# The key parts of attention's first three batches turned into a bank of their own, and other places for gate, up, h, u and turn stages in the tables of layers 0 and 1

## The chip, the cores and the metric

The kernel runs on one core of one Trainium2 chip. The metric is the device time of one execution in microseconds (us). The engines are PE (TensorE), DVE (VectorE), ACT (ScalarE), POOL (GpSimd) and SP (SyncE); the first four compute here, and SP starts most of the transfers.

## What is computed

Four layers, one after the other, on x of 8 sequences ("batches" b = 0 to 7) x 512 tokens x 256 channels. Each batch is handled as 4 tiles of 128 tokens. Cut to what matters:

```python
# layer 0: a gated recurrence, then a gated MLP; weights ternary, inputs of 8 bits
mx = layernorm(x) * (1 + sc_msa) + s_msa
i, f, g = bitlinear(mx, wi), sigmoid(bitlinear(mx, wf)), bitlinear(mx, wg)
o = rmsnorm(scan(silu(i) * (1 - f), f)) * silu(g)
x = x + g_msa * bitlinear(o, wo)
gate, up = split(bitlinear(layernorm(x) * (1 + sc_mlp) + s_mlp, wm1))    # 1024 each
x = x + g_mlp * bitlinear(silu(gate) * up, wm2)
# layer 1: a convolution with per-batch gates, a merge with the style, a feed-forward
h = merge([harmonics(pre(rmsnorm(x))), style]);  x = x + ffn_w2(gelu(ffn_w1(h)))
# layer 2: attention, 16 heads of 16 channels, with a row maximum taken first
q, k, v = rope(x @ wq), rope(x @ wk), x @ wv;  x = x + softmax(q k / 4) v @ wo  # and an MLP
# layer 3: a state-space scan and a feed-forward
```

## The kernel before, in words

After a setup of some 90 us (weights are quantised on the chip), layers 0 and 1 run from about 90 us to 856 us, and layers 2 and 3 from there to the end.

**Layers 0 and 1** are one software pipeline of about nine steps. Each engine has a table: `PE_TURN`, `ACT_TURN`, `DVE_TURN`, `POOL_TURN`. An entry is (stage, number, ahead): in step b the engine issues that stage for batch b + ahead if this batch exists. An engine issues its entries strictly in the table's order, and a semaphore holds an entry until its input is there and its output place is free. Everything queued behind a held entry on that engine waits as well. The notes below write "gate 6" for entry number 6 of stage gate, whatever its batch.

The stages that the change touches, with the line under which the profile shows them:

- `gate n` and `up n` (PE, L91, `k_psum<-k_t_wm,l_qT`): the two halves of layer 0's MLP for 512 columns, 2 matmuls each. All gates use PSUM bank 4 and all ups bank 5. `silu n` (ACT, L1214) reads gate n out of bank 4, so gate n+1 waits for silu n. `h n` (DVE, L1608) multiplies up n, out of bank 5, by it, so up n+1 waits for h n. `amaxh` (DVE, L1618), `hw` (DVE, L1612, and POOL, L1040), `ssqh` (ACT, L1151), `qsh` (DVE, L1484 to L1488) and `hq` (ACT, L1223, and PE) follow from h.
- `merge n` (PE, `k_psum<-l_w_merge,k_arena_b`, 4 matmuls): layer 1's merge of one tile into bank 3. DVE's `merge n` (L1743 and L1745) reads it, after DVE's `base n` (L1734), so PE's merge n+1 waits for DVE's merge n.
- `s 0` and `rinv 0` (DVE, L1727 to L1729 and L1700): row scales of 4 values that `base` and `merge` need.
- `u n` (DVE, L1546): one tile of layer 0's recurrence output of the next batch. `ssqu n` (ACT, L1151) sums its squares, and POOL's `sgn` (L1007) goes on with it.
- `f1 n` (PE, `k_psum<-k_arena_b,l_w_f`, 4 matmuls of 128x512 in pairs) and `f2 n` (PE, L1468): layer 1's feed-forward, in banks 6, 7 and others; f1 0 is independent of the MLP above.
- `xn` (ACT, L1248), `turn n` (PE, L97, `k_psum<-k_ident,l_xn`) and `xT n` (ACT, L1255): layer 1's input, normalised, turned over and copied. `proj n` (PE, L91, `k_t_ifg`; ACT, L1181 to L1183): layer 0's projections of batch b+2 (on PE) or b+1 (on ACT). `fi 0` (PE, L97) is the first entry of the next step. `pre 0` (PE) uses what xT 0 and xT 1 copied.

**Attention** has one order for all engines (`TURN`). Of each of its 8 batches e and 4 tiles n, DVE splits the turned q and k into bfloat16 parts (`split`, L2284 to L2288), PE turns the query parts (`qturn n`) and the key parts (`kturn n`), 8 transposes each (L97, `k_psum<-l_identb,l_part`), and ACT copies each out of PSUM (L2036). Both kinds go through bank 0, so each of them waits for ACT's copy of the one before. Batch 0's share of this stands beside the last steps of layers 0 and 1.

Of the kernel before, what the change touches and what calls it, by code (L numbers as in the profile page):

```python
# [78 lines left out]
def tok(t):  # L79
    return slice(t * P, (t + 1) * P)  # L80
# [52 lines left out]
def setup(nc, io, main, mean, ident, mod0, arena_a, arena_b, arena_c, x_res, x_loaded):  # L133
# [466 lines left out]
    ("o", 2, 1), ("gate", 3, 0), ("up", 2, 0), ("merge", 0, -1), ("gate", 4, 0), ("up", 3, 0), ("o", 3, 1), ("setup", 0, 46), ("gate", 5, 0),  # L600
# [6 lines left out]
    ("proj", 3, 2), ("pre", 0, 0))  # L607
DVE_TURN = (
# [1159 lines left out]
PRE = 3 * HD  # L1768
# [70 lines left out]
def attention(nc, io, ident, nT, mods, mod2, mod3, prep3, arena_a, arena_b, arena_c, x_res, psum, front):  # L1839
# [70 lines left out]
    def turn_bank(e, n):  # L1910
        return n + (6 if e else 4)

    def qk_bank(e):
        return 6 if e else 4
# [74 lines left out]
    def act(act, items, final=None):  # L1989
        for stage, n, e in items:  # L1990
# [27 lines left out]
            elif stage == "turn":  # L2018
                act.wait_ge(turned.sem, turned.at(e, n + 1))
                act.activation(xT[:, n, :], psum[:, turn_bank(e, n), :], ACT.Identity, scale=scale1[:, n, e:e + 1],  # L2020
                               bias=shift1[:, n, e:e + 1]).then_inc(xT_ready.sem, 1)
            elif stage == "qkv":
                act.wait_ge(qkv_ready.sem, qkv_ready.at(e, n + 1))
                if n == 0 and e >= 2:
                    act.wait_ge(pv_ready.sem, pv_ready.at(e - 2, NG * T))
                elif n == 0:
                    act.wait_ge((values_cleared, ones_ready)[e], 1 + e * HEADS // 2)
                values = v[e % 2][:, n, 0:HEADS * VSTEP].rearrange("p (h c) -> p h c", c=VSTEP)[:, :, 0:HD]
                act.activation(values, psum[:, v_bank(e), 0:D].rearrange("p (h d) -> p h d", h=HEADS), ACT.Copy).then_inc(v_ready.sem, 1)
            elif stage in ("qturn", "kturn"):  # L2030

                i = 0 if stage == "qturn" else 1
                if n == 0 and e:
                    act.wait_ge(dup_loaded.sem, dup_loaded.at(e, 0))
                act.wait_ge(qk_turned.sem, qk_turned.at(e, 2 * n + i + 1))
                act.activation(early[0:2 * PRE, i, :, tok(n)], bf(0)[0:2 * PRE, :].rearrange("p (h n) -> p h n", h=8),  # L2036
                               ACT.Copy).then_inc(early_ready.sem, 1)
# [3 lines left out]
    def pe(pe, items, final=None):  # L2041
        for stage, n, e in items:
# [105 lines left out]
            elif stage in ("qturn", "kturn"):  # L2148

                i = 0 if stage == "qturn" else 1  # L2150
                if i:
                    pe.wait_ge(early_ready.sem, early_ready.at(e, 2 * n + 1))
                else:
                    pe.wait_ge(parts_ready.sem, parts_ready.at(e, n + 1))
                    if n:
                        pe.wait_ge(early_ready.sem, early_ready.at(e, 2 * n))
                    elif e:
# [3 lines left out]
                for h in range(HEADS // 2):  # L2161
                    last = turn(nc, bf(0)[0:2 * PRE, tok(h)], part[:, i, 2 * h:2 * h + 2, :, :].rearrange("p h a d -> p (h a d)"), identb[:])
                last.then_inc(qk_turned.sem, 1)
# [614 lines left out]
```

## Time and profile before

| | |
|---|---|
| device time, 3 runs | 1952.10, 1957.49, 1957.84 us; median 1957.49 |
| the execution that was profiled | 1953.37 us, of which the span from first to last instruction is 1951.6 us |
| PE busy | 1715.5 us, 88% of the span |
| DVE busy | 1312.7 us, 67% |
| ACT busy | 1112.6 us, 57% |
| POOL busy | 611.0 us, 31% |
| share of the last chain of work | PE 41%, DVE 8%, ACT 6% |

A row of a timeline gives the start, the busy time, the engine, the line, the operation, what it writes and reads, the shape and the number of instructions in the row. In square brackets stands how long the engine had been idle before it and who ended that. A row of waits gives who waited for whom, the sum, how often, and the longest.

### The profile page before, as it was taken

What the parts mean: (1) busy time and instruction counts of PE and PEld (TensorE: products, weight loads), DVE (VectorE), ACT (ScalarE), POOL (GpSimd) and SP (SyncE); (2) the same over time, 40 slices, a digit from 0 to 9 for tenths busy, and PEclk for the clock granted to TensorE, in tenths of its full rate; (3) what the DMA queues carried; (4) which work ended last, traced back from release to release, by engine and by line L of the source; (5) the groups of instructions that cost most, each with busy time, mean ns of one, the idle gap of its engine ahead of it and who ended that gap; (6) DMA issues with size and microseconds to landing.
All of it is one profiled execution on the core that took longest, in us unless ns stands there. A gap on an engine that the chain in (4) does not pass through costs nothing.

```text
span 1951.6 us, 25700 instructions
## 1 busy us (share of the span) xinstructions
PE 1715.5 (88%) x8463; PEld 1015.6 (52%) x8463; DVE 1312.7 (67%) x2873; ACT 1112.6 (57%) x2118; POOL 611.0 (31%) x880
## 2 busy tenths in 40 slices
PE   2365576999989999988999999999999998999998
PEld 1144344667557657552445454544445444676766
DVE  5756877887876665577868686767686734656550
ACT  6644667878768763344675757565757564222221
POOL 0145655856645633610101010100001002334332
PEclk9755788989999999998999999999999999999999
DMA  9450000000000002303120303030303005000000
GB/s 375 123 167 1 24 6 20 20 1 20 15 1 14 20 4 67 66 18 68 26 47 11 61 2 71 2 68 5 68 5 68 5 3 152 3 11 22 12 22 22
DMA packets 94422, 83.57 MB, mean 43 GB/s; under 512 B 9881, under 2 KB 87842, under 8 KB 94034
## 3 DMA queue, kind: packets, MB, share of 16 engines
q1 hardware_dynamic: 94192, 81.91, 15.3%
q8 instruction: 68, 1.11, 0.2%
q14 instruction: 64, 0.52, 0.1%
q10 hardware_dynamic: 98, 0.03, 0.0%
HBM read 51.26 MB, written 5.09 MB: 29 GB/s over the span
## 4 chain that ended last, share of the span: by engine, by line
PE 41%; DVE 8%; ACT 6%; issue 1%; POOL 1%; POOLq 0%; DVEq 0%; ACTq 0%
PE k_psum L91 13%; PE k_psum L2536 6%; PE k_psum L2062 5%; PE k_psum L2123 5%; PE k_psum L2176 5%; PE k_psum L2053 4%; PE k_psum L97 3%; DVE l_small L2212 2%; ACT l_prob L2001 2%; ACT L2001 1%; ACT L2017 1%; ACT l_gu L2017 1%; DVE l_xn L2285 1%; DVE l_small L2199 1%; DVE l_xn L2287 1%
## 5 line engine op out<-in xcount | busy, mean ns | idle before, releaser
L2212 DVE TENSOR_REDUCE l_small<-k_psum 128x1 f32<-128x512 f32 x512 | 328.8, 684 | 124.6 <-PE k_psum L2176 121.7
L2001 ACT ACTIVATE l_prob<-k_psum 128x512 f32<-128x512 f32 x512 | 286.4, 596 | 196.6 <-PE k_psum L2053 193.4
L1985 POOL TENSOR_TENSOR k_x_res<-k_x_res,k_arena_a 128x256 f32<-128x256 f32 x32 | 23.3, 727 | 418.8 <-DVE k_arena_a L2256 418.8
L2062 PE MATMUL k_psum<-l_prob,l_v 128*32 128x512 f32 x1024 | 138.1, 612 | 0.2
L2123 PE MATMUL k_psum<-k_arena_a,l_gu 128*128 128x256 f32 x512 | 135.5, 393 | 0.7 <-ACT l_gu L2017 0.7
L91 PE MATMUL k_psum<-l_turned_over,k_arena_a 128*128 128x512 f32 x256 | 120.8, 596 | 4.2 <-ACT l_gu L2017 4.2
L91 PE MATMUL k_psum<-k_arena_b,l_w_f 128*128 128x512 f32 x256 | 123.9, 612 | 0.0
L1468 PE MATMUL k_psum<-l_w_f,k_arena_b 128*128 128x256 f32 x512 | 122.7, 386 | 0.2 <-ACT k_arena_b L1282 0.2
L91 PE MATMUL k_psum<-l_hT,k_arena_b 128*128 128x512 f32 x256 | 114.3, 592 | 0.0
L2536 PE MATMUL k_psum<-k_arena_b,l_gu 128*128 128x256 f32 x512 | 113.0, 379 | 0.0
L2123 PEld LDWEIGHTS k_psum<-k_arena_a,l_gu 128*128 128x128 f32 x512 | 97.9, 197 | 19.8 <-issue 2.2
L2481 ACT ACTIVATE l_gu<-k_psum,k_arena_c 128x512 f32<-128x512 f32 x64 | 44.0, 688 | 112.1 <-PE k_psum L91 112.1
L2536 PEld LDWEIGHTS k_psum<-k_arena_b,l_gu 128*128 128x128 f32 x512 | 96.7, 190 | 16.3 <-issue 3.8
L1468 PEld LDWEIGHTS k_psum<-l_w_f,k_arena_b 128*128 128x128 f32 x512 | 95.2, 192 | 14.0 <-ACT k_arena_b L1282 0.4
L91 PE MATMUL k_psum<-k_t_wm,l_qT 128*128 128x512 bf16 x256 | 81.0, 429 | 20.9 <-DVE k_arena_a L1608 14.1
L2053 PE MATMUL k_psum<-l_qT,l_kT 99*128 99x512 bf16 x256 | 88.1, 388 | 9.8 <-ACT l_prob L2001 6.7
L2053 PE MATMUL k_psum<-k_arena_b 99*128 99x512 bf16 x256 | 87.4, 385 | 10.2 <-ACT l_prob L2001 9.2
L2176 PE MATMUL k_psum<-k_arena_b 96*128 96x512 bf16 x256 | 90.7, 393 | 3.2 <-DVE l_small L2212 1.6
L91 PE MATMUL k_psum<-k_arena_a,l_xT 128*128 128x512 f32 (+1 forms) x256 | 90.7, 498 | 0.4 <-DVE l_xn L2273 0.4
L2176 PE MATMUL k_psum<-l_kT,l_qT 96*128 96x512 bf16 x256 | 87.0, 390 | 4.4 <-DVE l_small L2212 2.6
L2597 DVE TENSOR_TENSOR l_add<-k_psum,k_arena_c 128x256 f32<-128x256 f32 x32 | 13.6, 423 | 96.6 <-PE k_psum L2536 96.6
L1214 ACT ACTIVATE k_arena_a<-k_psum,l_small 128x512 f32<-128x512 f32 x64 | 43.9, 686 | 57.5 <-PE k_psum L91 57.3
(390 smaller groups left out, 3786.6 us busy)
## 6 DMA issues: line engine op xcount, KB each, us to landing
su_raw<-in_L_cond_wa SPq DMA_DIRECT2D x6, 1536.0 KB, 22.4
k_arena_b<-k_arena_c SPq DMA_DIRECT2D x32, 192.0 KB, 3.5
k_x_res<-in_x SPq DMA_DIRECT2D x1, 4096.0 KB, 19.7
k_arena_b<-k_arena_c SPq DMA_DIRECT2D x32, 128.0 KB, 3.2
out<-k_x_res SPq DMA_DIRECT2D x8, 512.0 KB, 2.9
l_mod_mlp<-mod SPq DMA_DIRECT2D x8, 384.0 KB, 3.6
l_qT<-k_arena_c SPq DMA_DIRECT2D x16, 192.0 KB, 3.7
l_kT<-k_arena_c SPq DMA_DIRECT2D x16, 192.0 KB, 3.2
```

The lines of the kernel that those rows point to most:

```text
L91: last = nc.tensor.matmul(out, w, m, start=(i == 0), stop=(i == len(pairs) - 1), **kw)
L97: return nc.tensor.matmul(out, in_, ident, is_transpose=True, start=True, stop=True)
L1214: ac.activation(h[:, t // 2, t % 2 * 512:(t % 2 + 1) * 512], psum[:, 4, :], ACT.Silu, scale=deq2[:, t // 2:t // 2 + 1]).then_inc(sgate_rea ...
L1468: last = pe.matmul(psum[:, 6 + i % 2, 0:D], gu[:, f, tok(i)], w_f2[:, f, :], start=(f == 0), stop=(f == KF - 1))
L2001: act.activation(prob[:, s % 2, j, :], psum[:, 2 + n % 2, :], ACT.Exp, scale=float(HD) ** -0.5).then_inc(exp_ready.sem, 1)
L2053: pe.matmul(psum[:, 2 + n % 2, :], kT[e % 2][:, head, tok(s % T)], qT[e % 2][:, head, :], start=True, stop=True).then_inc(st_ready.sem, 1)
L2062: last = pe.matmul(psum[j * BLOCK:(j + 1) * BLOCK, 4, :], v[e % 2][:, kt, at:at + BLOCK], prob[:, n % 2, j, :], start=(kt == 0), stop=(kt ...
L2123: last = pe.matmul(psum[:, mlp_bank(e, t), 0:D], gu[:, f, tok(t)], w_2[:, f, :], start=(f == 0), stop=(f == KF - 1))
L2176: pe.matmul(psum[:, s_bank(e, n), :], qT[e % 2][0:SROWS, n // T, tok(n % T)], kT[e % 2][0:SROWS, n // T, :], start=True, stop=True).then_i ...
L2212: dve.tensor_reduce(mx[:, n % T, n // T:n // T + 1], psum[:, s_bank(e, n), :], AX.X, ALU.max).then_inc(max_ready.sem, 1)
L2481: act.activation(gu[:, n, :], psum[:, n % 2, :], ACT.Gelu_apprx_tanh, bias=b_1[:, n:n + 1]).then_inc(gu_ready.sem, 1)
L2536: last = pe.matmul(psum[:, 2 + n % 2, 0:D], gu[:, f, tok(n)], w_2[:, f, :], start=(f == 0), stop=(f == KF - 1))
```

## The change

1. `part_bank` gives attention's batches 0, 1 and 2 bank 1 for the key parts; queries stay in bank 0. For these batches kturn n no longer waits for ACT's copy of qturn n but for that of kturn n-1, and qturn n for that of qturn n-1. Batches 3 to 7 stay as they were.
2. ACT: xT 0 stands behind proj 2, not ahead of it.
3. PE: f1 0 stands ahead of up 4, and up 5, 6 and 7 stand each one or two places later, behind merge 1, f1 1 and merge 2. Near the end of the step, turn 0 stands behind proj 2 and f2 4, and turn 1 behind f2 5.
4. DVE: h 2 stands ahead of s, rinv and base 0, u 0 ahead of base 0, h 3 ahead of u 1 and merge 0, h 4 ahead of u 2, and amax 3 behind u 2.

```diff
@@ ACT_TURN
-    ... ("ssq2", 0, 0), ("ssq", 2, 2), ("xT", 0, -1),
-    ("proj", 2, 1), ("xl2", 3, 0), ("xT", 1, -1), ...
+    ... ("ssq2", 0, 0), ("ssq", 2, 2),
+    ("proj", 2, 1), ("xT", 0, -1), ("xl2", 3, 0), ("xT", 1, -1), ...
@@ PE_TURN
-    ("mods", 1, 1), ("up", 4, 0), ("f1", 0, -2), ("up", 5, 0), ("gate", 6, 0), ("merge", 1, -1), ("gate", 7, 0), ("up", 6, 0), ("f1", 1, -2),
-    ("up", 7, 0), ("merge", 2, -1), ("f1", 2, -2), ("f1", 3, -2), ("merge", 3, -1), ("f1", 4, -2), ("hq", 0, 0), ("hq", 1, 0),
+    ("mods", 1, 1), ("f1", 0, -2), ("up", 4, 0), ("gate", 6, 0), ("merge", 1, -1), ("up", 5, 0), ("gate", 7, 0), ("f1", 1, -2), ("up", 6, 0),
+    ("merge", 2, -1), ("up", 7, 0), ("f1", 2, -2), ("f1", 3, -2), ("merge", 3, -1), ("f1", 4, -2), ("hq", 0, 0), ("hq", 1, 0),
@@ PE_TURN, end of the step
-    ("f2", 2, -2), ("xq", 2, 2), ("f2", 3, -2), ("turn", 0, 0), ("proj", 2, 2), ("f2", 4, -2), ("turn", 1, 0), ("xq", 3, 2), ("f2", 5, -2),
+    ("f2", 2, -2), ("xq", 2, 2), ("f2", 3, -2), ("proj", 2, 2), ("f2", 4, -2), ("turn", 0, 0), ("xq", 3, 2), ("f2", 5, -2), ("turn", 1, 0),
@@ DVE_TURN
-    ... ("h", 1, -2), ("xw", 3, 0), ("s", 0, -3), ("rinv", 0, -3),
-    ("base", 0, -3), ("h", 2, -2), ("u", 0, -1), ("amax", 3, 0), ("u", 1, -1), ("h", 3, -2), ("merge", 0, -3), ("u", 2, -1), ("h", 4, -2),
+    ... ("h", 1, -2), ("xw", 3, 0), ("h", 2, -2), ("s", 0, -3), ("rinv", 0, -3),
+    ("u", 0, -1), ("base", 0, -3), ("h", 3, -2), ("u", 1, -1), ("merge", 0, -3), ("h", 4, -2), ("u", 2, -1), ("amax", 3, 0),
@@ attention
+    def part_bank(e, i):
+
+        return i if e < 3 else 0
@@ ACT, stage qturn or kturn
-                act.activation(early[0:2 * PRE, i, :, tok(n)], bf(0)[0:2 * PRE, :].rearrange("p (h n) -> p h n", h=8),
+                act.activation(early[0:2 * PRE, i, :, tok(n)], bf(part_bank(e, i))[0:2 * PRE, :].rearrange("p (h n) -> p h n", h=8),
@@ PE, stage qturn or kturn
-                    pe.wait_ge(early_ready.sem, early_ready.at(e, 2 * n + 1))
+                    pe.wait_ge(early_ready.sem, early_ready.at(e, 2 * n if part_bank(e, 1) else 2 * n + 1))
...
-                        pe.wait_ge(early_ready.sem, early_ready.at(e, 2 * n))
+                        pe.wait_ge(early_ready.sem, early_ready.at(e, 2 * n - 1 if part_bank(e, 1) else 2 * n))
...
-                    last = turn(nc, bf(0)[0:2 * PRE, tok(h)], part[:, i, 2 * h:2 * h + 2, :, :].rearrange("p h a d -> p (h a d)"), identb[:])
+                    last = turn(nc, bf(part_bank(e, i))[0:2 * PRE, tok(h)], part[:, i, 2 * h:2 * h + 2, :, :].rearrange("p h a d -> p (h a d)"), identb[:])
```

**PE, the middle of a step, before.** From gate 5 (with up 4) to f1 2 and 3 of a full step; `k_t_wm1` are gates and ups, `l0_w_f1` is f1 and `l0_w_merge` is merge.

```order
L97 MATMUL k_psum<-k_ident,l0_si 128x128 x2
L91 MATMUL k_psum<-k_t_wm1,l0_qT2 128x512 x4
L91 MATMUL k_psum<-k_arena_b,l0_w_f1 128x512 x2
L91 MATMUL k_psum<-k_t_wm1,l0_qT2 128x512 x4
L91 MATMUL k_psum<-l0_w_merge,k_arena_b 128x256 x4
L91 MATMUL k_psum<-k_t_wm1,l0_qT2 128x512 x4
L91 MATMUL k_psum<-k_arena_b,l0_w_f1 128x512 x2
L91 MATMUL k_psum<-k_t_wm1,l0_qT2 128x512 x2
L91 MATMUL k_psum<-l0_w_merge,k_arena_b 128x256 x4
L91 MATMUL k_psum<-k_arena_b,l0_w_f1 128x512 x4
```

**The same place of the changed kernel.** It is again from gate 5 on.

```order
L97 MATMUL k_psum<-k_ident,l0_si 128x128 x2
L91 MATMUL k_psum<-k_t_wm1,l0_qT2 128x512 x2
L91 MATMUL k_psum<-k_arena_b,l0_w_f1 128x512 x2
L91 MATMUL k_psum<-k_t_wm1,l0_qT2 128x512 x4
L91 MATMUL k_psum<-l0_w_merge,k_arena_b 128x256 x4
L91 MATMUL k_psum<-k_t_wm1,l0_qT2 128x512 x4
L91 MATMUL k_psum<-k_arena_b,l0_w_f1 128x512 x2
L91 MATMUL k_psum<-k_t_wm1,l0_qT2 128x512 x2
L91 MATMUL k_psum<-l0_w_merge,k_arena_b 128x256 x4
L91 MATMUL k_psum<-k_t_wm1,l0_qT2 128x512 x2
L91 MATMUL k_psum<-k_arena_b,l0_w_f1 128x512 x4
```

Up 4 has gone behind f1 0, where it stands in one row with gate 6; up 5 has gone behind merge 1 to gate 7, up 6 behind f1 1, and up 7 behind merge 2.

**DVE, the same part of a step, before.** L1608 is h (2, 3, 4 here), L1546 is u (0, 1, 2), L1727 to L1734 are s, rinv and base 0, L1515 is amax 3 and L1743 with L1745 merge 0.

```order
L1727 TENSOR_TENSOR l_small<-l_small 128x4
L1728 TENSOR_SCALAR l_small<-l_small 128x4
L1729 TENSOR_SCALAR l_small<-l_small 128x4
L1700 RECIPROCAL l_small<-l_small 128x4
L1734 SCALAR_TENSOR_TENSOR l_xn<-l_style,l_small,l_b_merge 128x256
L1608 SCALAR_TENSOR_TENSOR k_arena_a<-k_psum,l_small,k_arena_a 128x512
L1546 TENSOR_TENSOR k_arena_c<-k_psum,k_arena_c 128x256
L1515 TENSOR_REDUCE l_small<-k_arena_a 128x3
L1546 TENSOR_TENSOR k_arena_c<-k_psum,k_arena_c 128x256
L1608 SCALAR_TENSOR_TENSOR k_arena_a<-k_psum,l_small,k_arena_a 128x512
L1743 SCALAR_TENSOR_TENSOR l_xn<-k_psum,l_small,l_xn 128x256
L1745 SCALAR_TENSOR_TENSOR l_xn<-k_psum,l_small,l_xn 128x256
```

**The same place of the changed kernel, from rinv on.** The rows begin with rinv and u 0; h 2 and s stand just ahead of them.

```order
L1700 RECIPROCAL l_small<-l_small 128x4
L1546 TENSOR_TENSOR k_arena_c<-k_psum,k_arena_c 128x256
L1734 SCALAR_TENSOR_TENSOR l_xn<-l_style,l_small,l_b_merge 128x256
L1608 SCALAR_TENSOR_TENSOR k_arena_a<-k_psum,l_small,k_arena_a 128x512
L1546 TENSOR_TENSOR k_arena_c<-k_psum,k_arena_c 128x256
L1743 SCALAR_TENSOR_TENSOR l_xn<-k_psum,l_small,l_xn 128x256
L1745 SCALAR_TENSOR_TENSOR l_xn<-k_psum,l_small,l_xn 128x256
L1608 SCALAR_TENSOR_TENSOR k_arena_a<-k_psum,l_small,k_arena_a 128x512
L1546 TENSOR_TENSOR k_arena_c<-k_psum,k_arena_c 128x256
L1515 TENSOR_REDUCE l_small<-k_arena_a 128x3
```

u 2, the last L1546 here, now stands behind h 4, the last L1608 here; before, u 2 stood ahead of h 4.

## Rows read from the trace of the kernel before

**Rows 1.** The page: the span and each engine's busy time.

```profile
span 1951.6 us, 25700 instructions
PE 1715.5 (88%) x8463; PEld 1015.6 (52%) x8463; DVE 1312.7 (67%) x2873; ACT 1112.6 (57%) x2118; POOL 611.0 (31%) x880
```

**Rows 2.** Waits of PE over the whole span.

```profile
PE k_psum L97 <- ACT l_xn L1248: 22.8, 7, 6.6
...
PE k_psum L91 <- DVE k_arena_a L1608: 14.1, 12, 2.7
...
PE k_psum L97 <- ACT k_arena_c L2036: 5.4, 7, 1.7
```

**Rows 3.** Timeline of all engines, step b = 3, middle.

```profile
420.83 0.59 PE L91 MATMUL k_psum<-k_t_wm,l_qT 128*128 128x512 bf16 x2 [0.21 <-ACT k_arena_a L1214]
...
421.88 0.59 PE L91 MATMUL k_psum<-k_t_wm,l_qT 128*128 128x512 bf16 x2 [0.45 <-DVE k_arena_a L1608]
...
422.31 1.88 PE L91 MATMUL k_psum<-k_arena_b,l_w_f 128*128 128x512 f32 x4
...
422.56 0.41 DVE L1546 TENSOR_TENSOR k_arena_c<-k_psum,k_arena_c 128x256 f32<-128x256 f32 x1
...
422.89 0.74 DVE L1608 SCALAR_TENSOR_TENSOR k_arena_a<-k_psum,l_small,k_arena_a 128x512 f32<-128x512 f32 x1
...
423.09 0.40 ACT L1151 ACTIVATE l_junk<-k_arena_c 128x256 f32<-128x256 f32 x1
...
423.49 0.67 ACT L1214 ACTIVATE k_arena_a<-k_psum,l_small 128x512 f32<-128x512 f32 x1
...
424.02 1.03 PE L91 MATMUL k_psum<-k_t_wm,l_qT 128*128 128x512 bf16 x4
...
424.89 1.89 PE L91 MATMUL k_psum<-l_w_merge,k_arena_b 128*128 128x256 f32 x8
425.01 0.74 DVE L1608 SCALAR_TENSOR_TENSOR k_arena_a<-k_psum,l_small,k_arena_a 128x512 f32<-128x512 f32 x1
...
427.71 0.48 DVE L1745 SCALAR_TENSOR_TENSOR l_xn<-k_psum,l_small,l_xn 128x256 f32<-128x256 f32 x1
...
429.89 0.74 DVE L1608 SCALAR_TENSOR_TENSOR k_arena_a<-k_psum,l_small,k_arena_a 128x512 f32<-128x512 f32 x1
...
433.72 0.48 DVE L1745 SCALAR_TENSOR_TENSOR l_xn<-k_psum,l_small,l_xn 128x256 f32<-128x256 f32 x1
...
434.79 1.89 PE L91 MATMUL k_psum<-l_w_merge,k_arena_b 128*128 128x256 f32 x8
```

**Rows 4.** The same place in step b = 4.

```profile
487.70 2.40 DVE L1728 TENSOR_SCALAR l_small<-l_small 128x4 f32<-128x4 f32 x1
487.73 2.35 POOL L1040 TENSOR_TENSOR k_arena_a<-k_arena_a,l_n_m 128x1024 f32<-128x1024 f32 x1 [0.95 <-ACT l_junk_h L1151]
...
492.11 0.59 PE L91 MATMUL k_psum<-k_t_wm,l_qT 128*128 128x512 bf16 x2 [2.71 <-DVE k_arena_a L1608]
```

**Rows 5.** Timeline, end of step b = 4 and start of the next.

```profile
539.60 0.66 PE L97 MATMUL k_psum<-k_ident,l_xn 128*128 128x128 f32 x4 [2.86 <-ACT l_xn L1248]
540.09 0.82 PE L91 MATMUL k_psum<-k_t_ifg,l_qT 128*128 128x256 bf16 x6
...
540.75 1.89 PE L1468 MATMUL k_psum<-l_w_f,k_arena_b 128*128 128x256 f32 x8
...
546.62 0.47 ACT L1183 ACTIVATE k_arena_c<-k_psum,l_small 128x256 f32<-128x256 f32 x1
...
547.41 0.38 PE L97 MATMUL k_psum<-k_ident,k_arena_c 128*128 128x128 f32 x2
```

**Rows 6.** Timeline of PE, attention's turns of batches 0 and 1.

```profile
785.92 0.62 PE L97 MATMUL k_psum<-l_identb,l_part 128*96 128x128 bf16 x8 [1.65 <-ACT k_arena_c L2036]
...
876.39 0.65 PE L97 MATMUL k_psum<-l_identb,l_part 128*96 128x128 bf16 x8 [0.68 <-ACT k_arena_c L2036]
```

**Rows 7.** Busy time by stretch: PE, PEld, DVE, ACT, POOL, then the granted clock.

```profile
411.00:419.00 8.00, 8.00 (x31) 5.65 (x31) 5.58 (x15) 3.73 (x10) 4.45 (x4) 0.57 0.00 1
```

6 rows, old and new, of tables (ACT_TURN, DVE_TURN) are left out of this document.

## The prediction, made before the changed kernel was run

> **What bounds the kernel now.** The page first [rows 1]: PE is busy in 1715.5 of 1951.6 us, DVE in 1312.7, so the layers' engines run close together and the end is set mostly by PE and by those short chains through DVE and ACT that hold it. The list of PE's waits then says which ones [rows 2]: in layers 0 and 1 the two large recurring ones are turn 0 for ACT's xn (22.8 us, 7 times) and up for DVE's h (14.1 us, 12 times); attention's turns wait 5.4 us, 7 times, for ACT's copies. The change touches just these three. Whether it removes them, the timeline of one full step has to say. In step b = 3 the middle runs nearly without a stop: gate 5 at 420.83, up 4 at 421.88 after a wait of 0.45, f1 0 at 422.31, up 5 with gate 6 from 424.02, and merge 3 at 434.79 [rows 3]. Beside it DVE's h, u and merge and ACT's ssqu and silu interleave with hardly any slack. In step b = 4 the same place is held for 2.71 us [rows 4], because h stands behind s, a tiny operation that took 2.40 us while POOL's hw (2.35 us) ran.
>
> **The tables' middle part.** I follow one full step, b = 3, with the new order and the durations of [rows 3]. Two matmuls of a gate or up occupy PE for 0.43 us (421.88 to 422.31), four of f1 for 1.71 us (422.31 to 424.02), merge for the same.
>
> Gate 5 ends its issue at 420.83 + 0.43 = 421.26. The new order goes on with f1 0, until 422.98, and only then up 4. This removes the wait of 0.45. But h 4 reads up 4. Before, h 4 started 1.01 us behind up 4 with u 2 (0.41) ahead of it, so I take 0.65 us from up to h: h 4 at 423.63, done at about 424.3. And now u 2 stands behind h 4 on DVE: u 2 at 424.3, done 424.7. On ACT nothing has been moved here: ssqu 2 still stands ahead of silu 5. So silu 5, which before ran at 423.49, waits for ssqu 2 (0.40 us from ssqu to silu; with the accumulator's read about 0.6 from u): 425.2, done 425.85. Gate 6 needs it, for all gates use bank 4. Gate 6 starts at about 425.95, and PE, which finished up 4 at 423.4, stands idle for 2.5 us, where before it did not wait. Queued behind gate 6 on PE are merge 1 and up 5, and so h 5, DVE's merge 1 and all that follow. This cross-engine loop (f1 0, up 4, h 4, u 2, ssqu 2, silu 5, gate 6) is what I see as the price of the change.
>
> Merge 1 then runs from 426.4, up 5 from 428.1, gate 7, f1 1 from 429.0, up 6 from 430.7; PE could start merge 2 at 431.1. DVE's merge 1 must be done first: from h 5 (425.01) to its end (427.71 + 0.48 = 428.19) took 3.18 us. With h 5 at 428.75 it ends at 431.93. A second new wait: 0.9 us. Merge 2 runs until 433.7, up 7 follows, h 7 at 434.4 (429.89 before). DVE's merge 2 ended 434.20 - 429.89 = 4.31 us after h 7 began; that gives 438.7, while PE has f1 2 and 3 only until 437.6. A third: 1.2 us. Merge 3 starts at 438.8 against 434.79: **4.0 us later** (waits of 4.6, less 0.6 that were there). What follows, the MLP's quantisation (qsh, hq) from h 7 on, is later by the same 4 to 4.5 us, and it leads by way of layer 0's result to xn and turn 0; so I see no slack that would take it up. That is steps 2, 3 and 6, which have no long wait here before: 3 x 4.0 = 12.0. In steps 4 and 5 the old wait of 2.71 and one of about 0.9 behind it go (h 2 no longer stands behind s), and the same new ones come: 4.6 - 3.6 = +1.0 each, 2.0 in all. Steps 1 and 7 lack f1 or u, which are part of the loop: I take half of a full step, 2.0 each, 4.0. Step 0 has neither merge nor f1: 0.5. Sum of this part: **+18.5 us**. Bounds: by full hiding of the second and third wait and with the chain 1 us shorter, 1.5 us a full step, some +5 in all; upward, if each pause is also followed by a stretch at the lower clock, see the third rival.
>
> DVE's s and base behind h: s may still be caught by POOL's hw, as the row of 2.40 us shows [rows 4]; then base, merge 0 and h 3 are late instead of h 2. I put nothing on it, for h 3 is not what PE waits for first in the new order; unhidden it would cost up to the same 2.4 us a step. The Trainium skill has the rule behind the row ("SBUF — State Buffer", Who interferes with whom): DVE and GpSimd share one pair of ports under an exclusive lock, and the loser is blocked for the whole of the other's instruction. The two rows of 2.40 and 2.35 us that start 0.03 us apart agree; by the rule the s of the new order would be freed no earlier than before, so the delay moves and is not removed.
>
> **The turn part.** Turn 0 waits 2.86 us in step 4 [rows 5]. Proj 2 (540.09 to 540.75, 0.66) and f2 4 (8 matmuls in the row of 1.89 at 540.75; I take 1.7, as for f1, whose row says 1.88) are put ahead, so the wait itself nearly vanishes. But fi 0 of the next step needs ACT's proj 3, which ended at 547.09, 0.32 us before fi 0 began (547.41) [rows 5], and proj 3 is set by a chain over POOL and ACT (mx2, ssq2), not by PE. So PE gets to fi 0 earlier and waits there: a gain of 0.25 in each of steps 2 to 4, 0.5 in steps 0 and 1, where ACT's xT 0 is out of the way of proj 2, and a loss of 0.2 to 0.4 in steps 5 to 7, where turn 0 waited little, and where the copy xT 1 now stands directly ahead of pre 0. Sum **-0.7 us**. Bounds: nothing, and a full 2.4 us in each of the five long waits, -12.
>
> **The bank.** In attention a kturn waited 0.68 for the copy of the qturn ahead of it, and one qturn 1.65 [rows 6]; all are 5.4 us [rows 2]. With two banks the copy (1.02 us) runs under the other turn. A part comes back: DVE's split is next in line for some of them. I take **-3.5 us**, between 0 (the next wait takes all) and -5.4 with 1 more for splits that start earlier. Bank 1 is free there; batches 3 to 7 are not changed.
>
> **Sum.** 18.5 - 0.7 - 3.5 = +14.3 us on the profiled execution's 1953.4 (span 1951.6 and 1.8 around it): 1967.7. The median of the runs shown, 1957.5, lies 4.1 higher; against it the forecast is **1971.8, say 1972 us**. About 0.3%, or 5.9 us, is what a measurement of this kernel can tell from no change.
>
> **The rivals.**
> *Faster: the waits go and the new ones don't come.* If silu 5 isn't held by ssqu 2 (if the up-to-h and u-to-ssqu steps are as short as the row spacing allows and POOL or ACT run ahead), then h is freed from s (8 of the 14.1 us), turn 0 gives up to 12, and the bank 3.5: some -20, 1937 us. It decides at gate 6: this rival needs PE's pause there below about 0.7 us. For it: h 2's 2.71 us is a real loss on PE in two steps. Against it: the order on three engines forces the loop, whatever the durations.
> *Same: the pauses only change places.* Steps lengthen by 1.5 us instead of 4, since the tail of the step waits for turn 0 anyway: then +5 from the middle, -3 to -5 from turns, -3.5 from the bank, 1954 to 1957 us. For it: 22.8 us of waits at turn 0 look like slack [rows 2]. Against: xn hangs on the same chain from h 7.
> *Slower still, by the clock.* In the 8 us around the dots and gates of step 3 PE is busy all the time and is still granted only 0.57 of full speed on average, a mixture of 1.2 and 2.4 GHz [rows 7]. If each new pause sends the following f1 and merge (some 3.4 us at full rate) to the lower level, 6 steps lose some 2 to 3 us more: 1972 + 15 = 1987 us. The Trainium skill has such a rule ("TensorE: Matmul & The Clock Gate", HAM oscillation): pauses in which the engine waits can drop its clock to 1.2 GHz, and the next matmuls start slow. The row shows the lower level, but behind stretches of narrow matmuls rather than behind a pause.
>
> **How the numbers follow.** Forecast (the loop costs 2 to 5 us in full steps): 0.56, 1964 to 1980. Slower by the clock too: 0.10. Pauses only change places: 0.16. Faster: 0.18. The range of 8 in 10 leaves out the fastest half of the last case and the slowest tail: 1945 to 1987. Over 0.3% faster 0.19, within 0.15, slower 0.66.
>
> **What the changed profile would show.** Right: PE's gate 6 (the row of four behind f1 0 and up 4) with an idle of 2 to 3 us put down to ACT L1214 in steps 2 to 6; merges waiting for DVE L1745 by about 1 us; waits of PE on h nearly gone; turn 0's wait on xn below 1 us, and one at fi 0 on ACT L1183 in its stead; waits on L2036 gone for batches 0 to 2; the distance from one step's dots to the next 3 to 4 us longer. Wrong: no idle ahead of gate 6, or steps as long as before, or a step's tail that is shorter by what its middle lost.

## The result: slower, about 1.2% to 1.3%

| kernel | median us | runs | ratio to before | 95% interval |
|---|---|---|---|---|
| before, beside the first comparison | 1957.66 | 4 | | |
| changed | 1979.82 | 4 (1971.93 to 1987.99) | 1.0118 | 1.0066 to 1.0170 |
| changed, measured once more | 1980.18 | 5 (1975.91 to 1986.54) | 1.0129 | 1.0107 to 1.0150 |

The forecast was 1972 us, slower, with a range of 1945 to 1987. The median is 22 to 25 us above before, where the sum had said 14. One execution of the changed kernel was profiled at 1987.99 us, at the slow end of its runs, another at 1975.91. Both are used below.

The page of the changed kernel (1987.99 us), first its span and busy times as in [rows 1]:

```profile
span 1986.2 us, 25700 instructions
PE 1736.2 (87%) x8463; PEld 1022.9 (52%) x8463; DVE 1311.8 (66%) x2873; ACT 1113.1 (56%) x2118; POOL 609.9 (31%) x880
```

The count of instructions is the same, and DVE, ACT and POOL worked as long as before, to 1.1 us. The span is 34.6 us longer than the one of [rows 1]. PE was busy for 20.7 us more with the same 8463 matmuls; the other 13.9 us are idle time. PE's waits over the whole span, answering [rows 2]:

```profile
PE k_psum L91 <- ACT k_arena_a L1214: 22.1, 14, 2.8
...
PE k_psum L91 <- DVE l_xn L1745: 16.3, 14, 4.4
...
PE k_psum L97 <- ACT k_arena_c L1183: 7.7, 5, 3.1
...
PE k_psum L97 <- ACT l_xn L1248: 7.2, 5, 3.4
...
PE k_psum L97 <- DVE k_arena_c L1546: 5.4, 6, 1.3
```

The turns' wait on xn fell from 22.8 to 7.2 us. In steps 2 to 4 it is below 1 us, as forecast; in steps 0 and 1 it is still 3.37 and 2.26. The wait on h (L1608) fell from 14.1 to 1.4 us. In their place stand gates waiting for silu (L1214), merges for DVE's merges (L1745, 2.9 us in one wait between 262 and 830 us of the kernel before), fi 0 for proj (L1183) and o 3 for u 0 (L1546). The first three are the forecast's list of new waits; the one for u 0 it had left out.

The timeline of step b = 3, answering [rows 3]:

```profile
432.62 0.48 PE L97 MATMUL k_psum<-k_ident,l_si 128*128 128x128 f32 x2 [1.20 <-DVE k_arena_c L1546]
...
432.93 0.59 PE L91 MATMUL k_psum<-k_t_wm,l_qT 128*128 128x512 bf16 x2
...
433.36 1.88 PE L91 MATMUL k_psum<-k_arena_b,l_w_f 128*128 128x512 f32 x4
...
435.08 0.59 PE L91 MATMUL k_psum<-k_t_wm,l_qT 128*128 128x512 bf16 x2
...
435.71 0.75 DVE L1608 SCALAR_TENSOR_TENSOR k_arena_a<-k_psum,l_small,k_arena_a 128x512 f32<-128x512 f32 x1 [0.95 <-PE k_psum L91]
436.38 0.41 DVE L1546 TENSOR_TENSOR k_arena_c<-k_psum,k_arena_c 128x256 f32<-128x256 f32 x1
...
436.83 0.42 ACT L1151 ACTIVATE l_junk<-k_arena_c 128x256 f32<-128x256 f32 x1 [1.52 <-DVE k_arena_c L1546]
...
437.25 0.67 ACT L1214 ACTIVATE k_arena_a<-k_psum,l_small 128x512 f32<-128x512 f32 x1
...
438.06 1.01 PE L91 MATMUL k_psum<-k_t_wm,l_qT 128*128 128x512 bf16 x2 [2.38 <-ACT k_arena_a L1214]
...
438.86 3.17 PE L91 MATMUL k_psum<-l_w_merge,k_arena_b 128*128 128x256 f32 x8
...
445.75 1.99 PE L91 MATMUL k_psum<-l_w_merge,k_arena_b 128*128 128x256 f32 x8 [0.70 <-DVE l_xn L1745]
...
452.59 1.99 PE L91 MATMUL k_psum<-l_w_merge,k_arena_b 128*128 128x256 f32 x8 [0.98 <-DVE l_xn L1745]
```

Read it as a relay. Gate 5 starts at 432.93, f1 0 at 433.36, up 4 at 435.08, h 4 at 435.71, u 2 at 436.38, its sum of squares at 436.83, silu 5 at 437.25, gate 6 at 438.06 after an idle of 2.38 us. The same 2.38 stands in front of gate 6 in each of the steps 2 to 6. Merge 2 and 3 wait 0.70 and 0.98. From the issue's end of gate 5 (433.36) to merge 3 (452.59) it is 19.2 us; before it was 13.5, and by the forecast's steps 17.5.

The missing 1.7 us are in the rows at 438.06 and 438.86. Merge 1 took 3.17 us, where it was 1.89 before, and gate 6 in front of it 1.01 against 0.59. The granted clock of that stretch, with the columns of [rows 7]:

```profile
430.00:438.90 8.90, 5.32 (x20) 2.44 (x19) 7.85 (x15) 5.36 (x17) 5.81 (x8) 0.95 0.00 1
438.90:442.00 3.10, 3.10 (x10) 2.39 (x9) 0.21 (x1) 0.74 (x2) 0.00 (x0) 0.59 0.00 0
```

A granted clock of 0.59 means that behind the idle time PE was at the lower of its two levels (1.2 GHz) for most of the 3.1 us. This does not follow every such pause. In the other profiled execution the same idle is once followed by a slow merge and once not:

```profile
435.81 0.59 PE L91 MATMUL k_psum<-k_t_wm,l_qT 128*128 128x512 bf16 x2 [2.38 <-ACT k_arena_a L1214]
436.24 2.87 PE L91 MATMUL k_psum<-l_w_merge,k_arena_b 128*128 128x256 f32 x8
...
512.90 0.59 PE L91 MATMUL k_psum<-k_t_wm,l_qT 128*128 128x512 bf16 x2 [2.38 <-ACT k_arena_a L1214]
513.33 1.89 PE L91 MATMUL k_psum<-l_w_merge,k_arena_b 128*128 128x256 f32 x8
```

Of the five pauses of 2.38 us in steps 2 to 6, four were followed by a slow merge (3.1 us or more) in the execution of 1988 us, two (2.87 and 2.78 us) in that of 1976.

The same part of the program, from the start of the dots of step 1 to the start of the dots of step 8, took this long; first the kernel before, then the changed one (1987.99 us), then the changed one at 1975.91 us. PE's busy time and its matmuls come first behind the length:

```profile
262.32:756.56 494.24, 446.78 (x2386) 311.26 (x2387) 362.74 (x792) 354.32 (x849) 280.88 (x395) 0.94 0.06 18
```

```profile
268.10:792.44 524.34, 458.79 (x2386) 314.68 (x2387) 361.33 (x792) 354.89 (x849) 280.86 (x395) 0.93 0.06 17
```

```profile
264.54:786.38 521.84, 456.44 (x2387) 311.11 (x2388) 361.56 (x792) 354.34 (x849) 280.95 (x395) 0.93 0.06 17
```

The part is 30.1 us longer in one execution and 27.6 in the other, for the same matmuls. Of this 18.1 and 17.9 us are idle time. The other 12.0 and 9.7 us are busy time, and that is mostly the clock. (A merge behind a wait is also shown as 1.99 us instead of 1.89, by my estimate 1 to 2 us over all such rows.) How much of it the new pauses made isn't shown: this busy time differs between kernels without pauses of 2.38 us, too, from 443.4 us with u 0 and u 2 early to 451.4 with the merges ahead of hw, the last experiments below.

The nine executions of the changed kernel that were timed lie between 1971.93 and 1987.99 us, and their mean granted clocks go with the times, from 0.941 down to 0.932. The pauses make little of this spread. In the part above the two profiled executions differ by 2.5 us; of the 12.1 us between their spans 3.6 lie ahead of it and 6.0 behind it. The kernel before spread as well, over 12.8 us in 26 executions.

In attention the turns no longer wait for ACT. These are a kturn of batch 1's tile 0 and one of tile 1, which had waited 0.74 and 0.68 [rows 6 has the second]:

```profile
901.84 0.61 PE L97 MATMUL k_psum<-l_identb,l_part 128*96 128x128 bf16 x8
...
907.40 0.61 PE L97 MATMUL k_psum<-l_identb,l_part 128*96 128x128 bf16 x8
```

### The profile page after: what moved, and what is told of

Its sections match the earlier page's. It is cut to its first block, busy times and chain, and to the rows that moved or that the text cites. A ratio compares the mean times of both kernels' runs of the same rounds, so it can differ in the third digit from the quotient of the medians.

```text
span 1986.2 us, 25700 instructions
## 1 busy us (share of the span) xinstructions
PE 1736.2 (87%) x8463; PEld 1022.9 (52%) x8463; DVE 1311.8 (66%) x2873; ACT 1113.1 (56%) x2118; POOL 609.9 (31%) x880
## 4 chain that ended last, share of the span: by engine, by line
PE 40%; DVE 8%; ACT 5%; issue 1%; POOL 1%; POOLq 0%; DVEq 0%; ACTq 0%
PE k_psum L91 13%; PE k_psum L2540 6%; PE k_psum L2066 5%; PE k_psum L2180 5%; PE k_psum L2127 5%; PE k_psum L2057 4%; PE k_psum L97 3%; DVE l_small L2216 2%; ACT l_prob L2005 1%; ACT L2005 1%; ACT L2021 1%; ACT l_gu L2021 1%; DVE l_xn L2289 1%; DVE l_small L2203 1%; DVE l_xn L2291 1%
## 5 line engine op out<-in xcount | busy, mean ns | idle before, releaser
L2540 PEld LDWEIGHTS k_psum<-k_arena_b,l_gu 128*128 128x128 f32 x512 | 96.7, 190 | 16.3 <-issue 3.8
L91 PE MATMUL k_psum<-l_w_merge,k_arena_b 128*128 128x256 f32 x256 | 72.2, 432 | 16.3 <-DVE l_xn L1745 16.3
L1608 DVE SCALAR_TENSOR_TENSOR k_arena_a<-k_psum,l_small,k_arena_a 128x512 f32<-128x512 f32 x64 | 47.9, 748 | 51.2 <-PE k_psum L91 50.8
```

The lines of the kernel that those rows point to most:

```text
L91: last = nc.tensor.matmul(out, w, m, start=(i == 0), stop=(i == len(pairs) - 1), **kw)
L1608: V.scalar_tensor_tensor(out=part, in0=psum[:, 5, :], scalar=deq2[:, t // 2:t // 2 + 1], in1=part, op0=ALU.mult, op1=ALU.mult).then_inc(h_ ...
L2540: last = pe.matmul(psum[:, 2 + n % 2, 0:D], gu[:, f, tok(n)], w_2[:, f, :], start=(f == 0), stop=(f == KF - 1))
```

## The experiments

All times are set against runs of the kernel before on the same chip, and "faster" and "slower" in microseconds are worked out from the ratio of the two. Figures for the changed kernel itself (25 us slower) are from its second comparison. 0.1% is 2.0 us. "Waits" are those of PE between 262 and 830 us, the full steps of layers 0 and 1, in the profiled execution.

### Each part alone

**Bank only.** `part_bank` and its waits, all four tables as before.

> All four tables as before; attention's key parts of batches 0 to 2 in bank 1. My theory (the bank removes waits for ACT's copies and most of it stays): the waits of PE on the copies' line go for batches 0 to 2, 2 to 4 us faster than before, and the whole loss of the changed kernel lies in the tables. Rival (the next wait, DVE's split, takes all): the copies' waits go, the time is within 1 us of before.

Measured: 1951.45 us against 1954.25, ratio 0.9981 (0.9966 to 0.9995), that is 3.7 us faster. Over the whole span PE's turns wait for ACT's copies no more; a wait of 0.3 us of another line of PE is left. DVE's split took back next to nothing:

```profile
PE k_psum L97 <- DVE l_part L2292: 2.8, 4, 1.1
...
PE k_psum L2180 <- ACT k_arena_c L2040: 0.3, 1, 0.3
```

The split had cost 2.4 us in 4 waits before. So the bank is worth about what the forecast put on it (3.5), within an interval of 1.0 to 6.6.

**Gate and up only.** PE's middle part, everything else as before.

```diff
-    ... ("up", 4, 0), ("f1", 0, -2), ("up", 5, 0), ("gate", 6, 0), ("merge", 1, -1), ("gate", 7, 0), ("up", 6, 0), ("f1", 1, -2),
-    ("up", 7, 0), ("merge", 2, -1), ...
+    ... ("f1", 0, -2), ("up", 4, 0), ("gate", 6, 0), ("merge", 1, -1), ("up", 5, 0), ("gate", 7, 0), ("f1", 1, -2), ("up", 6, 0),
+    ("merge", 2, -1), ("up", 7, 0), ...
```

> Only PE's middle part changed (f1 0 ahead of up 4; up 5, 6, 7 later); DVE, ACT, turns and bank as before. My theory (the cost is the loop f1 0, up 4, h 4, u 2, ssqu 2, silu 5, gate 6): here u 2 still stands ahead of h 4, so gate 6 waits under 1 us and only merge 2 and 3 wait longer, about 1 us each in six steps: 8 to 12 us slower. Rival (PE's later ups cost by themselves, whatever DVE does): 18 us slower or more, with the 2.4 us in front of gate 6 still there.

Measured: 1971.09 against 1954.25, 1.0081 (1.0066 to 1.0096), 15.8 us slower: more than my 8 to 12, less than the rival's 18.

```profile
PE k_psum L91 <- DVE l_xn L1745: 16.3, 14, 4.4
...
PE k_psum L91 <- ACT k_arena_a L1214: 8.3, 10, 1.8
PE k_psum L91 <- DVE k_arena_a L1608: 8.1, 6, 2.7
```

The merges' waits are those of the changed kernel to the tenth, 16.3 against 2.9 before. The waits on silu are 8.3 (2.2 before), those on h 8.1 (12.1 before). Added up, 13.4 + 6.1 - 4.0 = 15.5 us, which is about the loss. In front of gate 6 of step 3 the wait is 0.94, not 2.38 (1.20 in steps 2 and 4, a little over the 1 us I had allowed): without DVE's new order the loop isn't closed, as expected. The merges' 13.4 us are near the 12 of my reading, though a single wait in step 1 is 4.41; what I had left out are the 6.1 us of the gates. The rival is right in one thing: PE's later ups cost much by themselves, more than half of the changed kernel's 25 us.

**DVE only.**

```diff
-    ... ("s", 0, -3), ("rinv", 0, -3), ("base", 0, -3), ("h", 2, -2), ("u", 0, -1), ("amax", 3, 0), ("u", 1, -1), ("h", 3, -2), ("merge", 0, -3), ("u", 2, -1), ("h", 4, -2), ...
+    ... ("h", 2, -2), ("s", 0, -3), ("rinv", 0, -3), ("u", 0, -1), ("base", 0, -3), ("h", 3, -2), ("u", 1, -1), ("merge", 0, -3), ("h", 4, -2), ("u", 2, -1), ("amax", 3, 0), ...
```

> Only DVE's table changed (h 2 ahead of s, h 3 and h 4 ahead of u 1 and u 2, base behind u 0). My theory: up's waits on h go (7 us in two steps), o 3 waits for u 0 by about 1.2 us in full steps, because s, now later, is caught by POOL's multiplication; gate 6 waits under 0.7 us. Sum between 4 us faster and 4 slower. Rival (DVE's order is the harmful part): over 10 us slower.

Measured: 1949.83 against 1954.25, 0.9975 (0.9959 to 0.9992), 4.9 us faster.

```profile
PE k_psum L97 <- DVE k_arena_c L1546: 4.2, 4, 1.7
PE k_psum L91 <- DVE k_arena_a L1608: 3.1, 2, 1.8
```

The waits on h fell by 9.0 us, and 4.2 us on u 0 came, as expected; those on silu rose from 2.2 to 5.6. With PE's ups where they had been, this part is a small gain.

**Turns only.** PE's end of the step and ACT's xT 0.

> Only the end of a step changed (turn 0 and 1 later on PE, xT 0 behind proj 2 on ACT). My theory: turn 0's wait of some 3 to 6 us goes, and a wait of about the same size comes at fi 0 (for ACT's proj 3): within 2 us of before. Rival (the wait is really removed): 10 us faster or more. Second rival (xT 0 and 1 late delay pre 0 and what follows it in layer 1): 5 us slower or more.

Measured: 1953.82 against 1954.25, 0.9991 (0.9981 to 1.0002): no difference that can be told, 1.8 us faster by the ratio.

```profile
PE k_psum L97 <- ACT k_arena_c L1183: 5.2, 5, 1.3
PE k_psum L97 <- ACT l_xn L1248: 3.9, 4, 2.3
...
PE k_psum L91 <- ACT k_arena_c L1183: 2.9, 1, 2.9
...
PE k_psum L97 <- ACT k_arena_b L1255: 2.4, 4, 0.8
```

The wait on xn fell from 16.2 to 3.9 us. At fi 0 it rose from 0.8 to 5.2, 2.9 us came at a projection, and 2.4 and 1.4 for xT on two lines: 12.3 us less of one, 11.1 more of others. The wait changed its place. (The waits on h were 8.3 us instead of 12.1 as well, which I had not expected; its cause stays open.)

The four parts add up to 15.8 - 4.9 - 1.8 - 3.7 = +5.4 us. Together they cost 25. So some 20 us are made by their meeting, give or take the intervals, which reach 2 to 4 us to either side of each figure.

### Opening the loop at either end

**u 2 put back.** The changed kernel, with u 2 ahead of h 4 on DVE.

```diff
-    ... ("merge", 0, -3), ("h", 4, -2), ("u", 2, -1), ("amax", 3, 0), ...
+    ... ("merge", 0, -3), ("u", 2, -1), ("h", 4, -2), ("amax", 3, 0), ...
```

> The changed kernel with u 2 put back ahead of h 4 on DVE, nothing else. My theory (loop through h 4, u 2, ssqu 2, silu 5): the wait in front of gate 6 falls from 2.4 to about 0.9 us, as in the run with PE's middle part alone, while the waits of merge 2 and 3 stay: 5 to 9 us faster than the changed kernel, some 14 us slower than before. Rival (the extra loss over PE's part alone comes from the clock or from h 2 and s): within 2 us of the changed kernel.

**silu 5 first.** The changed kernel, with silu 5 ahead of ssqu 2 on ACT.

```diff
-    ... ("ssqu", 2, 1), ("silu", 5, 0), ...
+    ... ("silu", 5, 0), ("ssqu", 2, 1), ...
```

> The changed kernel with silu 5 put ahead of ssqu 2 on ACT, nothing else. My theory: the loop is opened at its other end, the wait in front of gate 6 goes to about nothing, merge 2 and 3 still wait 0.7 and 1.0 us: 10 to 14 us faster than the changed kernel, 8 to 12 slower than before. Rival (gate 6's wait is only a place where PE idles for something later, such as h 7): the wait moves to merge 2 or hq, and under 3 us are won.

Measured: 1964.13 us, 1.0050 (1.0032 to 1.0068), and 1965.18 us, 1.0047 (1.0033 to 1.0060). Both are 15 to 16 us faster than the changed kernel (1.0129) by exchanging one pair of entries on one engine. The waits on silu, first with u 2 back, then with silu 5 first (17.6 in the changed kernel):

```profile
PE k_psum L91 <- ACT k_arena_a L1214: 8.7, 10, 2.2
```

```profile
PE k_psum L91 <- DVE l_xn L1745: 14.7, 14, 4.4
PE k_psum L91 <- ACT k_arena_a L1214: 7.6, 13, 1.8
```

Both gains are larger than I had expected (5 to 9 and 10 to 14 us). The waits on silu fell by 9 to 10 us and those on u 0 from 5.0 to 2.2 and 2.9, while some small ones rose. The part from the dots of step 1 to those of step 8 took 510.8 us with u 2 back and 508.2 with silu 5 first, 11 to 16 us less than in the changed kernel. The pause in front of gate 6 of step 3 is now 0.75 us with u 2 back, and the merge behind it is at full speed:

```profile
434.96 0.59 PE L91 MATMUL k_psum<-k_t_wm,l_qT 128*128 128x512 bf16 x2 [0.75 <-ACT k_arena_a L1214]
435.39 1.89 PE L91 MATMUL k_psum<-l_w_merge,k_arena_b 128*128 128x256 f32 x8
```

Both single exchanges give the same, which settles the loop: it needs all its links, and either end opens it. That what is left over between the waits and the time is the clock behind the long pauses is a reading of the profiles (of the pauses before gate 6 in steps 2 to 6 none is followed by a slow merge here). No experiment shows it, and the intervals of the runs are as wide as this rest. With the loop open the kernel is still 9 to 10 us slower than before: the merges still wait 16.3 and 14.7 us.

**Gate and up put back.** The changed kernel with PE's old middle part.

> The changed kernel with PE's middle part put back as before; DVE's order, the turns, xT 0 and the bank stay changed. My theory (the three other parts gave 3.7, 4.9 and 1.8 us alone, and all harm needs PE's late ups): they add, 8 to 12 us faster than before, and no wait of 2 us in front of gate 6. Rival (DVE's order and the turns hurt each other): no faster than before.

Measured: 1949.21 against 1954.77, 0.9966 (0.9950 to 0.9982), 6.6 us faster than before and some 32 faster than the changed kernel. That it is faster than before was expected; the gain is below my 8 to 12 us and below the sum of the three parts (10.4), though the interval (3.5 to 9.8) doesn't exclude the lower end. What holds PE here is u 0 and silu:

```profile
PE k_psum L91 <- ACT k_arena_a L1214: 6.2, 9, 1.1
PE k_psum L97 <- DVE k_arena_c L1546: 5.9, 6, 1.7
```

**Turns put back.** The changed kernel with the old end of the step and xT 0.

> The changed kernel with the end of PE's step and xT 0 on ACT put back. My theory (turn 0's wait only changes its place): within 3 us of the changed kernel, so 19 to 25 us slower than before. Rival (the later turns hurt once DVE's work is late): 6 us or more faster than the changed kernel.

Measured: 1982.67 against 1954.77, 1.0143 (1.0129 to 1.0156), 28 us slower than before. The changed kernel itself is 25 slower; within the intervals the turns neither help nor hurt, in the changed kernel either.

### The changed kernel again, and three repairs

> The changed kernel once more, since its first interval (0.7% to 1.7% slower) is as wide as the parts that are compared with it. By the run with the turns put back (28 us slower than before) less what the turns gave alone (1.8), 26 us slower; by my sum of the tables 14. The parts alone add up to 5.5 us, so either figure means that the parts hurt each other.

Measured: 1.0129 (1.0107 to 1.0150). The first figure was right, the sum of 14 too small.

**Merges ahead of hw.** With u 2 back, and on DVE merge 1 ahead of hw 1 and merge 2 ahead of hw 3.

```diff
-    ... ("base", 1, -3), ("hw", 1, -2), ("merge", 1, -3), ...
+    ... ("base", 1, -3), ("merge", 1, -3), ("hw", 1, -2), ...
...
-    ... ("base", 2, -3), ("hw", 3, -2), ("merge", 2, -3), ...
+    ... ("base", 2, -3), ("merge", 2, -3), ("hw", 3, -2), ...
```

> The changed kernel with u 2 ahead of h 4 and, on DVE, merge 1 ahead of hw 1 and merge 2 ahead of hw 3. My theory (what is left of the loss once the loop is open is PE's merges waiting for DVE's merges, 16.3 us of waits, because up 5 and 7 and so h 5 and 7 are late): these waits fall by about 1 us each where hw (1.22 us) stood ahead, 8 to 10 us in all; the time is 4 to 8 us less than with u 2 alone put back (9.8 slower than before), so 2 to 6 slower than before. Rival (the rest of the loss is the late h 7 and with it the quantisation of the MLP, which merges do not set): no gain, since hw and amaxh then come later.

Measured: 1974.08 against 1956.84, 1.0094 (1.0073 to 1.0115), 18.4 us slower than before and 9 slower than with u 2 back alone. My reading missed, and the rival, which said no gain, had not said such a loss. The merges' waits did fall, from 16.3 to 6.3 us. But the waits on h went from 0.5 to 14.2. What came is in the timeline of step 3, first with u 2 back alone, then with the merges first:

```profile
438.81 1.22 DVE L1612 TENSOR_TENSOR k_arena_a<-k_arena_a,l_n_m 128x1024 f32<-128x1024 f32 x1
...
439.76 2.48 POOL L1040 TENSOR_TENSOR k_arena_a<-k_arena_a,l_n_m 128x1024 f32<-128x1024 f32 x1 [5.16 <-ACT l_junk_h L1151]
```

```profile
439.40 2.35 POOL L1040 TENSOR_TENSOR k_arena_a<-k_arena_a,l_n_m 128x1024 f32<-128x1024 f32 x1 [5.18 <-ACT l_junk_h L1151]
...
439.55 3.27 DVE L1612 TENSOR_TENSOR k_arena_a<-k_arena_a,l_n_m 128x1024 f32<-128x1024 f32 x1
...
442.75 0.74 DVE L1608 SCALAR_TENSOR_TENSOR k_arena_a<-k_psum,l_small,k_arena_a 128x512 f32<-128x512 f32 x1
...
443.63 0.59 PE L91 MATMUL k_psum<-k_t_wm,l_qT 128*128 128x512 bf16 x2 [1.95 <-DVE k_arena_a L1608]
```

hw 1 used to start 0.95 us ahead of POOL's hw. Moved 0.74 us later, it starts 0.15 us behind it and takes 3.27 us instead of 1.22; h 6 and with it up 7 are late by 2 us. It is so in every step from 1 to 7 of the two profiles: 1.22 us when 0.95 ahead, 3.27 to 3.29 when 0.15 or 0.16 behind. It is the same kind of collision as in [rows 4]. That it makes the whole loss is read from the waits; no run moves hw alone.

**u 0 and u 2 early, and silu 5 too.** PE's middle part as before; on DVE h 2, then u 0, then s, and u 2 ahead of h 4. In the second kernel also silu 5 ahead of ssqu 2. DVE's first exchange, against the changed kernel:

```diff
-    ... ("h", 2, -2), ("s", 0, -3), ("rinv", 0, -3), ("u", 0, -1), ("base", 0, -3), ...
+    ... ("h", 2, -2), ("u", 0, -1), ("s", 0, -3), ("rinv", 0, -3), ("base", 0, -3), ...
```

> PE's middle part as before, u 2 ahead of h 4 and u 0 ahead of s on DVE, the rest changed. My theory: PE's wait for u 0 (5.9 us in the run with only PE's part put back) goes, since u 0 is no longer behind a small operation that POOL holds up; 2 to 6 us faster than that run, so 9 to 13 us faster than before. Rival (s and base are then still later and merge 0 and h 3 with them): no better than that run, 6.6 faster than before.

> As the last, and silu 5 ahead of ssqu 2 on ACT. My theory: with PE's up 4 ahead of f1 0 silu 5 was held by under 1 us; 0 to 4 us faster than the last, 9 to 16 faster than before. Rival (ssqu 2 later makes POOL's chain and proj late): slower than the last by some us.

Measured: 1947.11 against 1956.84, 0.9957 (0.9944 to 0.9970), and 1948.08, 0.9961 (0.9946 to 0.9976): 8.4 and 7.6 us faster than before, the two fastest kernels of this study, but each within the other's interval and within that of the kernel with only PE's part put back (0.9966). So neither of my gains is shown. The waits of the first say where the time is now:

```profile
PE k_psum L91 <- DVE k_arena_a L1608: 13.7, 11, 2.4
...
PE k_psum L91 <- ACT k_arena_a L1214: 2.7, 8, 1.0
```

The wait for u 0 has gone and that for silu has fallen to 2.7, but up waits 13.7 us for h, more than the 12.1 before the change. s is still held beside POOL's hw, and whoever stands behind it pays. In step 4:

```profile
484.98 2.36 POOL L1040 TENSOR_TENSOR k_arena_a<-k_arena_a,l_n_m 128x1024 f32<-128x1024 f32 x1 [0.96 <-ACT l_junk_h L1151]
...
485.75 1.60 DVE L1727 TENSOR_TENSOR l_small<-l_small 128x4 f32<-128x4 f32 x1
...
489.58 0.59 PE L91 MATMUL k_psum<-k_t_wm,l_qT 128*128 128x512 bf16 x2 [1.47 <-DVE k_arena_a L1608]
```

## Why the prediction was right, and where its sizes were off

**The loop: right.** The forecast had gate 6 wait 2.5 us; it waits 2.38 in each of the steps 2 to 6. Merge 2 and 3 wait 0.70 and 0.98 where 0.9 and 1.2 were said, and either exchange that opens the loop takes 15 to 16 us away. It could be worked out from the old trace alone, since the orders are fixed and each duration stood in a row. But the loop is not the whole price: PE's later ups cost 15.8 us alone, with no loop, by merges and gates that wait.

**The tables' middle part: right in its pauses, too small by the clock.** The term was +18.5 us. With the bank's gain (3.7) taken out, the kernel with the turns put back gives 28.0 + 3.7 = 31.7 for PE's and DVE's middle part. Split into idle and busy time of PE, from the dots of one step to those of the next, the difference to the kernel before is, in us:

| step | forecast | idle, 1988 us | idle, 1976 us | busy, 1988 us | busy, 1976 us |
|---|---|---|---|---|---|
| 1 | +2.0 | -1.5 | +0.8 | +4.8 | +5.4 |
| 2 | +4.0 | +4.1 | +2.9 | -0.5 | -0.3 |
| 3 | +4.0 | +4.3 | +3.4 | +1.4 | +1.4 |
| 4 | +1.0 | +1.2 | +0.2 | +1.8 | +0.2 |
| 5 | +1.0 | +2.6 | +2.0 | +1.6 | -0.1 |
| 6 | +4.0 | +5.2 | +6.4 | +2.6 | +2.5 |
| 7 | +2.0 | +2.1 | +2.2 | +0.5 | +0.6 |
| sum | 18.0 | 18.1 | 17.9 | 12.0 | 9.7 |

(The forecast here is that of the middle part; the idle time holds what the turns gave, too, which is near nothing.) The idle time is the forecast's, to 2 us in most steps; what the sum of 14 lacked is the busy time.

- *The clock.* I made it a rival of its own, 0.10 likely, with 2 to 3 us in six steps. The traces show it in part of the pauses: 1.7 us in step 3, four of five pauses in one execution and two of five in another. Some 5 us more of busy time are in step 1, whose gate waits 2.75 us and is followed by a slow merge in both. How much of the 10 to 12 us is due to pauses and how much the clock would have varied anyway stays open. The forecast and this rival were not two cases that exclude each other: the pauses came, and part of the clock's loss with them. The medians (1980) lie between the forecast and the rival's 1987 us, at the upper end of what the forecast allowed itself. The Trainium skill's rule that was set beside the rival ("TensorE: Matmul & The Clock Gate", HAM oscillation) is borne out by the row at 438.86: there a pause is directly followed by the lower level, which [rows 7] had shown only behind narrow matmuls. It is not borne out by each pause.
- *s behind h, put at nothing.* I argued that PE doesn't wait for h 3 first. True, but o 3 waits for u 0, which stands behind s too: 5.0 us of waits on L1546 in the changed kernel, 1.20 in step 3 alone. I had asked who waits for h 3 and not who waits for each of the entries behind s. That the sum of the idle time came out all the same is luck: the loop's pauses were 4.1 us a step where I had counted 4.6, 2.7 in five steps, and the waits on h fell by 11.6 us where I had taken off 9.0 (0.6 in three steps, 3.6 in two).
- *Step 1.* Counted at half of a full step. Its merges wait 1.76 and 4.41 us where one had waited 2.94, but the turns gave some of it back; its loss is busy time.

**The turns: right.** -0.7 us was forecast; alone they give -1.8 (-3.7 to +0.4). The wait of 12 us went from xn to fi 0's projection, another projection and xT. That the wait on xn would be below 1 us held in steps 2 to 4 and not in 0 and 1.

**The bank: right.** -3.5 forecast, -3.7 measured (-6.6 to -1.0). DVE's split, the feared next wait, rose from 2.4 to 2.8 us only.

**The rivals.** "Faster" was to be decided by whether gate 6 waits below 0.7 us; it waits 2.38. "The pauses only change places" describes the turns well but not the middle part, where 15 us of gates and 13 of merges came for 12 of h. The steps were to be 3 to 4 us longer; they are 2.6 to 7.8 longer in the execution of 1988 us.

## What to carry to other kernels

Where several engines run fixed orders, take a move as a question to each queue: write down what stands behind the moved entry on its engine, who on other engines waits for those, and follow the ring until it closes; then do the same for entries put behind something that can be held up. Parts can close such a ring together that none of them closes alone: here one part cost 15.8 us and three gained 10.4, 5 us in sum, and together they cost 25. And an idle time of PE should be priced with what its clock may do afterwards: here 18 us of new pauses came with 10 to 12 us of longer busy time.

## What the runs showed of the hardware that was not expected

- A pause of PE of 2.38 us was sometimes followed by some 3 us at the lower clock (a merge in 3.17 us) and sometimes not (1.89), in the same place of the same program. Pauses of 0.61 to 0.75 us before the same merge, with u 2 put back, were not followed by it in steps 2 to 6.
- A DVE multiplication of 128x1024 took 1.22 us when it started 0.95 us ahead of POOL's on another part of the same tensor, and 3.27 us when it started 0.15 us behind it. The one ahead isn't slowed (DVE's 1.22; POOL's 2.35, against 2.48 when it is the one behind). The kernel in which two such multiplications were put behind a merge lost 9 us against the one in which they were not.
